# Weighted values of the attention: values as the stationary side in four column tiles

## The chip, the cores and the metric

The kernel runs on one core of a Trainium2 chip, in one launch. The metric is the device time of one execution in microseconds. Three runs of the kernel before took 1446.60, 1447.99 and 1448.91 us; the median is 1447.99. All numbers are fp32 (or fp32r, the one-pass form that TensorE takes for some operands).

## The reference, cut to what matters

64 images of 2 x 104 x 104 pixels become 169 tokens of 128 features each; then come one attention layer and one layer of eight experts that choose their tokens, each with a residual and a norm. The change touches only the last product of the attention:

```
logits = logits_s - pdist2 * pscale[None, :, None, None]
attn = jax.nn.softmax(logits, axis=-1)                  # 8 heads, 169 x 169
out_s = jnp.einsum('bhij,bhjd->bhid', attn, v_s)        # 16 values a head
out_s = out_s.transpose(0, 2, 1, 3).reshape(b, l, c)
out = out_s @ wo + bo
```

The kernel doesn't divide the weights by their sum. It takes exponentials of the logits less their row's maximum, appends a column of ones to each head's values, so that the product gives the weighted values and the sum of the weights at once, and divides afterwards.

## The kernel before, in words

The program has two stages. `tower_tokens` makes tokens and attention, image by image; `experts` routes and runs the experts and the last norm. Only the first one changes.

**The pipeline of the first stage.** Every engine has its own program, written out by hand: a `body` that does one step for each of several images at once, each at another stage. In body i, `last` finishes image i (output projection, residual, norm), `att` is image a = i+1 (scores the other way round, exponentials, weighted values), `score` is b = i+2 (scores and their maxima), `proj` is p = i+3 (queries and keys), `tok` is c = i+4 (tokens). A loop runs four bodies a round. Engines meet at semaphores alone; each engine works through its list in order, so an instruction that waits holds up all that stand behind it on that engine.

**Layout.** The 169 tokens of an image are padded to TP = 170 and cut into two halves of HT = 85. Eight heads are two groups G of four heads g. `pT[85, G, g, k, 170]` holds the exponentials with the key token on the partitions (k is the half of the keys) and the query token along the row; `va[85, parity, k, head, 17]` holds 16 values and a one a head. PSUM bank `b5` serves in turn the values' projection (L430), the queries' projection (L449) and the weighted values.

**The weighted values.** `values(G, t)` (L412 to L420) makes them for one group of heads and one half t of the queries: for each of four heads and two halves of the keys a product whose stationary side is a piece of `pT` (85 x 85) and whose moving side is 17 columns of `va`; the result stands with the query token on the partitions. It is called four times a body: `values(0, 0)`, `values(0, 1)`, `values(1, 0)` and `values(1, 1)`, between other work of TensorE. One fp32 product appears in the trace as two loads of weights and two matmuls ("passes"); one of fp32r, like the scores L365 and L380 and the spreads L389, as one of each. Transposes by TensorE (L465, L477, L522, L529) are one pass each too.

**Around it.** In the order of TensorE's body: scores the other way round L365 (four rounds of four heads, each followed by ScalarE's exponentials L554), a body's small products, the first two value blocks around the scores L380 of the next image, three versions of the convolution L396, the spread of the queries L389, the third value block, the transposes of normed tokens L522 and of the maxima L529, the spread of the keys L389, the fourth value block. VectorE's body ends so: maxima L698, token norm, h2, split maxima L772 to L776, a cast of the turned maxima into the query operand (L779, which the next body's L365 waits for), then reciprocal L785 and scaling L788 of the weighted values, which wait for the last block. ScalarE's: key copy L593, query operands L560, tokens L598, key operands L560.

These lines say what the last block releases:

```
            if att:

                dve.wait_ge(s_pv, 2 * a + 2)
                ov = b5[0:HT, 0:2 * HEADS * (DH + 1)].rearrange("p (t h d) -> p t h d", t=2, d=DH + 1)
                V.reciprocal(oinv[:], ov[:, :, :, DH]).then_inc(s_oi, 1)
```

Of the kernel before, what the change touches and what calls it, by code (L numbers as in the profile page):

```python
# [8 lines left out]
ACT = mybir.ActivationFunctionType  # L9
# [9 lines left out]
TOK = GRID * GRID  # L19
# [4 lines left out]
KP = CH * PATCH * PATCH  # L24
E = 128
HEADS, DH, PP = 8, 16, 12
HT = (TOK + 1) // 2
TP = 2 * HT
# [16 lines left out]
MAX_ROW = 96  # L45
# [10 lines left out]
def i_par(r, ahead):  # L56

    return (r + ahead) % 2
# [7 lines left out]
def tower_tokens(nc, ctx, A, h2_dram, lg_dram):  # L66


    def sb(name, shape, dt=F32):
        return ctx.enter_context(nc.sbuf_tensor(name, shape, dt))  # L70

    def sem(name):
        return ctx.enter_context(nc.semaphore(name))
# [58 lines left out]
    kop = sb("kop", [KP, 2, 4, 2 * TP], F32R)  # L132
    ksq = sb("ksq", [KP, 2, TP])
    kbrow = sb("kbrow", [1, 2, KP])
    va = sb("va", [HT, 2, 2, HEADS, DH + 1])
    mx = sb("smax", [HT, 2, HEADS])
    mhi = sb("mhi", [HT, 2, HEADS], F32R)
    mp = sb("mp", [HT, 2, KP])
    pT = sb("pT", [HT, 2, 4, 2, TP])
    oinv = sb("oinv", [HT, 2, HEADS])  # L140
    o = sb("o", [HT, 2, E])
    oT = sb("oT", [KP, TP])
# [52 lines left out]
    s_ST = sem("s_scoresT")  # L195
    s_e = sem("s_exp")
    s_pv = sem("s_pv")
    s_oi = sem("s_oinv")
    s_on = sem("s_o")
    s_ot = sem("s_o_turned")  # L200
# [10 lines left out]
    def w(eng, s, v):  # L211

        if isinstance(v, int) and v <= 0:
            return
        eng.wait_ge(s, v)
# [60 lines left out]

    @block.gpsimd
    def _(pool):
        fills = ((gx[:, :, :, TOK:TP], 0.0), (yT[:, :, TOK:TP], 0.0), (mp[:, :, 0:MAX_ROW], 0.0), (mp[:, :, MAX_ROW:KP], 1.0), (va[:, :, :, :, DH:DH + 1], 1.0),
                 (mhalf[:], -0.5), (mv[:], 1.0), (ones[:], 1.0 / E), (npix[:], 1.0 / NPIX),  # L280
                 (spread[:].bitcast(F32), 0.0))
        assert len(fills) == FILLS
        for t, v in fills:
            nc.gpsimd.memset(t, v).then_inc(s_fill, 1)
        pool.wait_ge(s_fill, FILLS)
        pool.wait_ge(s_ct, 16)

        def gamma(i, q, r):

            pool.wait_ge(s_ld[r], (q + 1) * 16)  # L290
            w(pool, s_cv, i - 1)
            o = gx[:, r % 2, :, 0:TOK].rearrange("p v (a b) -> p v a b", b=GRID)
            px = xz[:, bass.ds(i * XZ, TOK)].rearrange("p (a b) -> p a b", b=GRID)
            pz = xz[:, bass.ds(i * XZ + TOK, ZT)].rearrange("p (a b) -> p a b", b=ZG)
            gm = gam[:].rearrange("p v (a b) -> p v a b", b=GRID)
            nc.gpsimd.tensor_tensor(o[:, 0], px, gm[:, 0], ALU.mult)
            for v, (dy, dx) in enumerate(((1, 0), (1, 1), (0, 0), (0, 1))):
                ins = nc.gpsimd.tensor_tensor(o[:, v + 1], pz[:, dy:dy + GRID, dx:dx + GRID], gm[:, v + 1], ALU.mult)  # L298
            ins.then_inc(s_gx, 1)

        def body(q, r):
            last, att, score, proj, tok, more, sums, devs = stages(q, r)
            i = q * UN + r
            if more:
                gamma(i + 5, q + 1 + (r + 1) // UN, (r + 1) % UN)
            if tok or last:
                pool.wait_ge(s_nb, 3 * (i + 4) + 3)
                nc.gpsimd.tensor_tensor(rs[:], ve[:], mhalf[0:HT, :], ALU.pow).then_inc(s_nr, 1)  # L308
            if devs:
                pool.wait_ge(s_iv, 2 * (q + 3))  # L310
                nc.gpsimd.tensor_tensor(istd[:], ivar[:], mhalf[:], ALU.pow).then_inc(s_is, 1)

        pipeline(pool, body)

    @block.tensor
    def _(pe):
# [25 lines left out]
        def half(t):  # L342
            return slice(t * HT, t * HT + HT)

        def body(q, r):
# [63 lines left out]
                pe.wait_ge(s_qc, 2 * p + n + 1)  # L409
                to_operand(n, s_rk, 2, khi, klo)  # L410

            def values(G, t):  # L412

                for h in range(4 * G, 4 * G + 4):
                    for k in range(2):
                        n = HT - k
                        at = (t * HEADS + h) * (DH + 1)
                        ins = mm(b5[0:HT, at:at + DH + 1], pT[0:n, G, h % 4, k, half(t)], va[0:n, i_par(r, 1), k, h, :],  # L418
                                 start=(k == 0), stop=(k == 1))
                return ins  # L420

            if att:
                scoresT(0)
# [69 lines left out]
            if att:  # L493
                pe.wait_ge(s_e, 4 * a + 2)
                if proj:
                    pe.wait_ge(s_ql, p + 1)
                elif score:
                    pe.wait_ge(s_ve, b + 1)
                values(0, 0)
            if score:  # L500
                scores(2)
                scores(3)
            if att:
                values(0, 1).then_inc(s_pv, 1)
            if more:
                pe.wait_ge(s_gx, c + 2)

# [6 lines left out]
                spread_q(1)  # L514
            if att:
                pe.wait_ge(s_e, 4 * a + 4)
                values(1, 0)
            if tok:
                pe.wait_ge(s_x, c + 1)
                w(pe, s_h2, i + 1 if last else 0)  # L520
# [11 lines left out]
                spread_k(0)  # L532
                spread_k(1)
            if att:
                values(1, 1).then_inc(s_pv, 1)

        pipeline(pe, body)

    @block.scalar
    def _(act):  # L540
        act.wait_ge(s_set, SETUP)
        act.wait_ge(s_fill, FILLS)
        activation = nc.scalar.activation

        def body(q, r):
            last, att, score, proj, tok, more, sums, devs = stages(q, r)
            i = q * UN + r
            a, b, p, c = i + 1, i + 2, i + 3, i + 4

            def exponentials(n):  # L550
                G, t = n // 2, n % 2
                act.wait_ge(s_ST, 4 * a + n + 1)
                w(act, s_pv, 2 * a - 1 + G)
                activation(pT[:, G, :, t, :].rearrange("p (u g) c -> p u g c", u=2),  # L554
                           ring[n % 2][0:HT, :, 0:2 * TP].rearrange("p u (g c) -> p u g c", g=2), ACT.Exp).then_inc(s_e, 1)

            def operand(to, spread_done, copied, n):

                act.wait_ge(spread_done, 2 * p + n + 1)
                activation(to[:, i_par(r, 3), 2 * n:2 * n + 2, :], ring[n % 2][:, :, 0:2 * TP], ACT.Copy).then_inc(copied, 1)  # L560

            if att:
                exponentials(0)
            if last:
                act.wait_ge(s_ot, i + 1)
                activation(oT[:], b7[:, 0:TP], ACT.Copy).then_inc(s_oT, 1)
            if att:
                exponentials(1)
            if proj:
                act.wait_ge(s_q, p + 1)  # L570
                w(act, s_rq, 2 * p)
                for G in range(2):
                    ins = activation(qhi[:, G, :], b5[:, G * TP:G * TP + TP], ACT.Identity, bias=qbias[:, G:G + 1])
                ins.then_inc(s_qh, 1)
                act.wait_ge(s_k, p + 1)
                w(act, s_kk, p)
                for G in range(2):
                    ins = activation(ksq[:, G, :], b6[:, G * TP:G * TP + TP], ACT.Square, bias=kbias[:, G:G + 1])
                ins.then_inc(s_sq, 1)
            if last:  # L580
                act.wait_ge(s_sb, i + 1)
                w(act, s_h2, i)
                activation(lraw[:], b4[0:HT, 0:2 * NEXP], ACT.Copy).then_inc(s_lr, 1)
            if devs:
                act.wait_ge(s_stp, q + 3)
                activation(stat[:].rearrange("p a b -> p (a b)"), b4[:, 2 * NEXP:2 * NEXP + 8], ACT.Copy).then_inc(s_st, 1)  # L586
            if att:
                exponentials(2)
                exponentials(3)
            if proj:  # L590
                act.wait_ge(s_kk, p + 1)
                w(act, s_rk, 2 * p)
                activation(khi[:], b6[:, 0:2 * TP].rearrange("p (g c) -> p g c", g=2), ACT.Copy).then_inc(s_kh, 1)  # L593
                operand(qop, s_rq, s_qc, 0)
                operand(qop, s_rq, s_qc, 1)
            if tok:
                act.wait_ge(s_xt, c + 1)
                activation(xT[:, i_par(r, 4), :], b7[:, 0:TP], ACT.Copy).then_inc(s_xT, 1)  # L598
            if proj:
                operand(kop, s_rk, s_kc, 0)  # L600
                operand(kop, s_rk, s_kc, 1)

        pipeline(act, body)

    @block.vector
    def _(dve):
# [72 lines left out]
        def body(q, r):  # L679
# [100 lines left out]
                              b6[MAX_ROW:KP, 0:TP].unsqueeze(1).to_broadcast([KP - MAX_ROW, HEADS, TP])).then_inc(s_q2, 1)  # L780
            if att:

                dve.wait_ge(s_pv, 2 * a + 2)
                ov = b5[0:HT, 0:2 * HEADS * (DH + 1)].rearrange("p (t h d) -> p t h d", t=2, d=DH + 1)
                V.reciprocal(oinv[:], ov[:, :, :, DH]).then_inc(s_oi, 1)  # L785
                dve.wait_ge(s_oi, a + 1)
                w(dve, s_ot, a)
                V.tensor_tensor(o[:].rearrange("p t (h d) -> p t h d", d=DH), ov[:, :, :, 0:DH],  # L788
                                oinv[:].unsqueeze(3).to_broadcast([HT, 2, HEADS, DH]), ALU.mult).then_inc(s_on, 1)
# [770 lines left out]
```

## Time and profile before

| | |
|---|---|
| runs, median of 3 | 1447.99 us (1446.60 to 1448.91) |
| span of the profiled execution | 1445.5 us |
| first stage, body after body | from about 50 us to some way into 1000 to 1050 us |
| TensorE busy in the span | 1202.2 us, 83% |
| VectorE, ScalarE, GpSimdE busy | 956.2, 610.6, 431.0 us |
| granted TensorE clock, mean | 0.894 |

The profiled execution's own time is its span, 1445.5 us from the first to the last instruction; a run's time is some 2.5 us longer, for what lies around it. Busy times are unions of the records of an engine. The records of matmuls overlap, because the next begins while the one before drains; so the cost of a matmul in a row of matmuls is read from the start of one to the start of the next, not from its own length. In the profile's rows an instruction is named by its line, its engine (PE is TensorE, PEld its weight loader, DVE VectorE, ACT ScalarE, POOL GpSimdE), its operation and its tiles, "out<-in"; a matmul's shape is given as the stationary side (rows*columns) and the moving one.

### The profile page before, as it was taken

The numbers are of one execution on the slowest core, as the hardware profiler recorded it, in microseconds if no ns is written. First come the engines' busy times: TensorE is split into PE (matmuls) and PEld (weight loads), VectorE is DVE, ScalarE is ACT, GpSimd is POOL, SyncE is SP. The second block draws the span as 40 slices with busy tenths as digits, with TensorE's granted clock in tenths as the row PEclk, the third lists the DMA queues.
The fourth block names the chain that finished last, engine by engine and source line by source line (L and its number), as shares of the span: only waits on it lengthen the run. The fifth ranks groups of instructions, "written<-read, shape, count | busy, mean of one in ns | idle before, by whom it ended". The sixth has DMA issues, their size and how long they took to land. (4 is left out here: it accounts for less than half of the span.)

```text
span 1445.5 us, 31766 instructions
## 1 busy us (share of the span) xinstructions
PE 1202.2 (83%) x10805; PEld 1150.5 (80%) x10805; DVE 956.2 (66%) x3126; ACT 610.6 (42%) x1217; POOL 431.0 (30%) x563
## 2 busy tenths in 40 slices
PE   5999999999999999999999999999801158777700
PEld 4999999999999999999999999999701146565500
DVE  4677777787777777777787777677447744432325
ACT  0554554554555554554555554455200023223207
POOL 3322122122213212122222213210000037777755
PEclk8999999999999999999999999999655579889955
DMA  4000000000000000000100100000070003333345
GB/s 135 1 7 27 8 26 6 27 26 8 26 5 26 21 12 27 6 26 5 28 26 5 28 5 8 7 7 7 9 239 19 0 23 68 53 54 51 50 110 220
DMA packets 55302, 52.16 MB, mean 36 GB/s; under 512 B 18783, under 2 KB 50464, under 8 KB 55000
## 3 DMA queue, kind: packets, MB, share of 16 engines
q1 hardware_dynamic: 43992, 43.17, 9.9%
q0 software_dynamic: 11264, 8.40, 4.4%
q8 instruction: 26, 0.43, 0.1%
q14 instruction: 20, 0.16, 0.0%
HBM read 35.58 MB, written 21.50 MB: 39 GB/s over the span
## 5 line engine op out<-in xcount | busy, mean ns | idle before, releaser
L418 PEld LDWEIGHTS bank<-va,pT 85*85 85x85 f32 (+1 forms) x4096 | 346.2, 157 | 0.4
L418 PE MATMUL bank<-va,pT 85*85 85x17 f32 (+1 forms) x4096 | 342.1, 226 | 0.0
L308 POOL TENSOR_TENSOR rs<-ve,mhalf 85x4 f32<-85x4 f32 x68 | 68.2, 1003 | 791.1 <-DVE ve L677 791.1
L698 DVE TENSOR_REDUCE smax<-ring 85x4 f32<-85x676 f32 x256 | 207.5, 850 | 36.5 <-PE ring L380 36.4
L554 ACT ACTIVATE pT<-ring 85x680 f32<-85x680 f32 x256 | 187.2, 732 | 84.9 <-PE ring L365 83.1
L560 ACT ACTIVATE qop<-ring 128x680 fp32r<-128x680 f32 x128 | 88.8, 736 | 237.5 <-PE ring L389 237.3
L779 DVE CAST qop<-bank 32x1360 fp32r<-32x1360 f32 x64 | 101.1, 1580 | 93.6 <-PE bank L529 93.6
L396 PE MATMUL bank<-gx,tokpack 128*128 128x170 f32 x640 | 142.8, 342 | 1.7 <-ACT stat L586 1.7
L380 PE MATMUL ring<-kop,qop 128*85 128x170 f32 x1024 | 131.5, 261 | 0.1
L365 PE MATMUL ring<-qop,kop 128*85 128x170 f32 x1024 | 128.1, 258 | 0.8 <-DVE qop L779 0.4
L298 POOL TENSOR_TENSOR gx<-xz,tokpack 128x169 f32<-128x169 f32 x256 | 124.5, 516 | 0.0
L1071 POOL DMA_INDIRECT acc_rows<-yw,sidx x64 | 103.3, 1613 | 36.1 <-issue 27.0
L1053 POOL DMA_INDIRECT xg<-h_rows,idx x64 | 64.4, 1007 | 140.6 <-issue 132.7
L380 PEld LDWEIGHTS ring<-kop,qop 128*85 128x85 f32 x1024 | 104.4, 154 | 0.4 <-ACT pT L554 0.3
L396 PEld LDWEIGHTS bank<-gx,tokpack 128*128 128x128 f32 x640 | 102.9, 204 | 1.9 <-issue 1.8
L365 PEld LDWEIGHTS ring<-qop,kop 128*85 128x85 f32 x1024 | 101.0, 156 | 1.5 <-DVE qop L779 0.9
L560 ACT ACTIVATE kop<-ring 128x680 fp32r<-128x680 f32 x128 | 87.4, 734 | 32.7 <-PE ring L389 32.7
L1156 PE MATMUL bH<-xgT,w 128*128 128x512 f32 x128 | 75.5, 675 | 27.9 <-DVE xgT L1387 27.9
L389 PE MATMUL ring<-qhi,spread 128*128 128x340 f32 x256 | 96.5, 380 | 0.0
L1207 ACT ACTIVATE hT<-bH,b1e 128x512 f32<-128x512 f32 x64 | 44.0, 687 | 122.8 <-PE bH L1156 121.9
L1166 PEld LDWEIGHTS bO<-w,hT 128*128 128x128 f32 x512 | 72.8, 207 | 27.9 <-issue 27.9
L389 PE MATMUL ring<-qlo,spread 128*128 128x340 f32 x256 | 87.2, 345 | 0.0
(208 smaller groups left out, 2270.3 us busy)
## 6 DMA issues: line engine op xcount, KB each, us to landing
xz<-in_xz SPq DMA_DIRECT2D x64, 182.5 KB, 2.7
acc_rows<-h_rows SPq DMA_DIRECT2D x1, 5408.0 KB, 21.0
fin<-acc_rows SPq DMA_DIRECT2D x7, 768.0 KB, 5.8
out_tokens<-fout SPq DMA_DIRECT2D x7, 768.0 KB, 3.4
w<-in_W SPq DMA_DIRECT2D x16, 256.0 KB, 3.2
h_rows<-h SPq DMA_DIRECT2D x64, 42.5 KB
h_rows<-h SPq DMA_DIRECT2D x64, 42.0 KB
tokpack<-in_tokpack SPq DMA_DIRECT2D x1, 1165.0 KB, 6.9
```

Source lines behind the costliest of these rows:

```text
L298: ins = nc.gpsimd.tensor_tensor(o[:, v + 1], pz[:, dy:dy + GRID, dx:dx + GRID], gm[:, v + 1], ALU.mult)
L365: ins = mm(ring[n % 2][0:HT, g // 2, g % 2 * TP:g % 2 * TP + TP], kop[:, i_par(r, 1), g, G * TP + t * HT:G * TP + t * HT + HT], qop[:, i_p ...
L380: ins = mm(ring[n % 2][0:HT, g // 2, g % 2 * TP:g % 2 * TP + TP], qop[:, i_par(r, 2), g, G * TP + t * HT:G * TP + t * HT + HT], kop[:, i_p ...
L389: ins = mm(ring[n % 2][:, u, 0:2 * TP], spread[:, first + k, 2 * n + u, :], part[:].rearrange("p g c -> p (g c)"), start=(k == 0), stop=(k ...
L396: ins = mm(b4[:, 0:TP], wt[:, v, :], gx[:, par, v, :], start=(v == 0), stop=(v == VER - 1))
L418: ins = mm(b5[0:HT, at:at + DH + 1], pT[0:n, G, h % 4, k, half(t)], va[0:n, i_par(r, 1), k, h, :], start=(k == 0), stop=(k == 1))
L554: activation(pT[:, G, :, t, :].rearrange("p (u g) c -> p u g c", u=2), ring[n % 2][0:HT, :, 0:2 * TP].rearrange("p u (g c) -> p u g c", g= ...
L560: activation(to[:, i_par(r, 3), 2 * n:2 * n + 2, :], ring[n % 2][:, :, 0:2 * TP], ACT.Copy).then_inc(copied, 1)
L698: V.tensor_reduce(mx[:, t, 4 * G:4 * G + 4].rearrange("p (u g) -> p u g", u=2), ring[n % 2][0:HT, :, 0:2 * TP].rearrange("p u (g c) -> p u ...
L779: V.tensor_copy(qop[MAX_ROW:KP, i_par(r, 2)].rearrange("p g (k c) -> p (g k) c", k=2), b6[MAX_ROW:KP, 0:TP].unsqueeze(1).to_broadcast([KP ...
L1071: nc.gpsimd.indirect_dma_start(out=acc_dram, in_=yw[:, 1 - u, k, :], in_offset=None, out_offset=bass.IndirectOffsetOnAxis(ap=sidx[:, 1 - u ...
L1156: mm(bH[f % 3][:], w1[:, p, f * 128:(f + 1) * 128], xgT[:, u, :], start=True, stop=True).then_inc(s_h, 1)
```

## The change

The sides of the product are exchanged. The stationary side is now `va` of one head, padded from 17 to 32 columns (the fill of ones now covers columns 16 to 31), and the moving side is `pT` of that head with all 170 query tokens. Head g of a group writes to partitions 32g to 32g+31 of `b5`, so that the four heads of a group have four column tiles of TensorE. `values` is called twice a body in place of four times, where `values(0, 0)` and `values(1, 0)` stood. The result has the head's values on the partitions; ScalarE copies it to a new tile `ou` in SBUF, and four transposes at the end of TensorE's body turn it back into `b5`, where VectorE reads it with 32 columns a head in place of 17.

```
-    va = sb("va", [HT, 2, 2, HEADS, DH + 1])
+    va = sb("va", [HT, 2, 2, HEADS, 32])
+    ou = sb("ou", [KP, 2, TP])
...
-            def values(G, t):
-
-                for h in range(4 * G, 4 * G + 4):
-                    for k in range(2):
-                        n = HT - k
-                        at = (t * HEADS + h) * (DH + 1)
-                        ins = mm(b5[0:HT, at:at + DH + 1], pT[0:n, G, h % 4, k, half(t)], va[0:n, i_par(r, 1), k, h, :],
-                                 start=(k == 0), stop=(k == 1))
-                return ins
+            def values(G):
+
+                for k in range(2):
+                    n = HT - k
+                    for g in range(4):
+                        ins = mm(b5[32 * g:32 * g + 32, G * TP:G * TP + TP], va[0:n, i_par(r, 1), k, 4 * G + g, :],
+                                 pT[0:n, G, g, k, :], start=(k == 0), stop=(k == 1))
+                ins.then_inc(s_pv, 1)
+
+            def values_by_token():
+
+                pe.wait_ge(s_ou, a + 1)
+                for t in range(2):
+                    for G in range(2):
+                        ins = nc.tensor.transpose(b5[0:HT, (2 * t + G) * KP:(2 * t + G + 1) * KP], ou[:, G, half(t)], ident[:])
+                ins.then_inc(s_ob, 1)
...
-                values(0, 0)
+                values(0)
...
-            if att:
-                values(0, 1).then_inc(s_pv, 1)
...
-                values(1, 0)
+                values(1)
...
-                values(1, 1).then_inc(s_pv, 1)
+                values_by_token()
...
+            if att:
+                act.wait_ge(s_pv, 2 * a + 2)
+                w(act, s_ob, a)
+                activation(ou[:], b5[:, 0:2 * TP].rearrange("p (g c) -> p g c", g=2), ACT.Copy).then_inc(s_ou, 1)
...
-                dve.wait_ge(s_pv, 2 * a + 2)
-                ov = b5[0:HT, 0:2 * HEADS * (DH + 1)].rearrange("p (t h d) -> p t h d", t=2, d=DH + 1)
+                dve.wait_ge(s_ob, a + 1)
+                ov = b5[0:HT, :].rearrange("p (t h d) -> p t h d", t=2, d=32)
```

Line numbers shift by 3 to 20 lines in the changed kernel. On TensorE, in the middle of a body, before: L418 are the value blocks (eight products each, "out<-in" and the result's shape), L380 the scores, L396 the convolution.

```order
L365 MATMUL ring<-qop,kop 85x170 x4
L418 MATMUL bank<-va,pT 85x17 x8
L380 MATMUL ring<-kop,qop 85x170 x8
L418 MATMUL bank<-va,pT 85x17 x8
L506 REGISTER_ALU
L396 MATMUL bank<-gx,tokpack 128x170 x3
```

The same place now, with L420 the value block, L383 the scores and L399 the convolution:

```order
L368 MATMUL ring<-qop,kop 85x170 x4
L420 MATMUL bank<-pT,va 32x170 x8
L383 MATMUL ring<-kop,qop 85x170 x8
L514 REGISTER_ALU
L399 MATMUL bank<-gx,tokpack 128x170 x3
```

The second block is gone, and the first one's eight products are 32 x 170. On TensorE, from the transposes at the end of a body into the next body, before:

```order
L529 MATMUL bank<-pack,mp 128x85 x2
L409 REGISTER_ALU
L389 MATMUL ring<-khi,spread 128x340
L389 MATMUL ring<-klo,spread 128x340
...
L389 MATMUL ring<-khi,spread 128x340
L389 MATMUL ring<-klo,spread 128x340
L418 MATMUL bank<-va,pT 85x17 x8
L359 ISA
L365 MATMUL ring<-qop,kop 85x170 x8
```

The same place now; L537 are the transposes of the maxima, L392 the spread of the keys, L429 the new transposes:

```order
L537 MATMUL bank<-pack,mp 128x85 x2
L412 REGISTER_ALU
L392 MATMUL ring<-khi,spread 128x340
L392 MATMUL ring<-klo,spread 128x340
...
L392 MATMUL ring<-khi,spread 128x340
L392 MATMUL ring<-klo,spread 128x340
L429 MATMUL bank<-pack,ou 85x128 x4
L362 ISA
L368 MATMUL ring<-qop,kop 85x170 x8
```

Four transposes stand in the place of the fourth block. On ScalarE, at the end of a body, now: L601 was L593, L568 was L560, L610 was L598, and L607 is the new copy.

```order
L601 ACTIVATE khi<-bank 128x340
L568 ACTIVATE qop<-ring 128x680 x2
L607 ACTIVATE ou<-bank 128x340
L610 ACTIVATE xT<-bank 128x170
L568 ACTIVATE kop<-ring 128x680 x2
```

The copy stands behind the query operands and ahead of the tokens' copy and the key operands.

## Rows read from the trace of the kernel before

**Rows 1.** The page's first part: busy us (share of span) by engine

```profile
PE 1202.2 (83%) x10805; PEld 1150.5 (80%) x10805; DVE 956.2 (66%) x3126; ACT 610.6 (42%) x1217; POOL 431.0 (30%) x563
```

**Rows 2.** Windows: from:to, length, busy us by engine, granted clock, DMA

```profile
50.00:100.00 50.00, 49.55 (x461) 48.82 (x460) 34.40 (x102) 25.35 (x49) 11.05 (x19) 0.93 0.02 5
100.00:200.00 100.00, 100.00 (x993) 99.60 (x992) 77.76 (x240) 53.07 (x108) 22.21 (x38) 0.98 0.08 21
...
300.00:400.00 100.00, 100.00 (x962) 99.73 (x962) 74.34 (x231) 50.61 (x101) 22.12 (x38) 0.95 0.08 20
400.00:500.00 100.00, 100.00 (x1014) 99.79 (x1012) 79.03 (x244) 52.52 (x107) 25.48 (x44) 1.00 0.05 13
```

**Rows 3.** Timeline of TensorE, one body: start us, us, what

```profile
501.23 0.31 PE L529 MATMUL bank<-pack,mp 85*128 85x85 f32 x2
...
502.65 1.32 PE L418 MATMUL bank<-va,pT 85*85 85x17 f32 x16
503.82 0.86 PE L365 MATMUL ring<-qop,kop 128*85 128x170 f32 x8
...
506.39 0.74 PE L449 MATMUL bank<-xT,pack 128*128 128x170 f32 x4
...
507.90 0.38 PE L465 MATMUL bank<-pack,yT 128*85 128x128 f32 x2
...
509.88 1.32 PE L418 MATMUL bank<-va,pT 85*85 85x17 f32 x16
511.05 0.86 PE L380 MATMUL ring<-kop,qop 128*85 128x170 f32 x8
511.74 1.32 PE L418 MATMUL bank<-va,pT 85*85 85x17 f32 x16
512.91 1.11 PE L396 MATMUL bank<-gx,tokpack 128*128 128x170 f32 x6
...
515.10 1.32 PE L418 MATMUL bank<-va,pT 85*85 85x17 f32 x16
...
516.45 0.24 PE L529 MATMUL bank<-pack,mp 85*128 85x85 f32 x1
```

**Rows 4.** Groups of instructions, 400 to 600 us: busy us, mean ns

```profile
L418 PE MATMUL bank<-va,pT 84*85 84x17 f32 x416 | 63.1, 228 | 0.0
...
L449 PE MATMUL bank<-xT,pack 128*128 128x170 f32 x53 | 9.9, 307 | 0.0
...
L465 PE MATMUL bank<-pack,yT 128*85 128x128 f32 x28 | 5.3, 273 | 0.0
```

**Rows 5.** Timeline of the weight loader in the setup

```profile
11.53 0.92 PEld L332 LDWEIGHTS bank<-kbrow,row 1*128 1x128 f32 x4 [1.00 <-DVE kbrow L642]
12.68 1.07 PEld L338 LDWEIGHTS bank<-tokpack 128*128 128x128 f32 x4 [0.22 <-issue]
```

**Rows 6.** One line's instructions, L338: ns min/median/max, first and last start

```profile
L338 PE MATMUL bank<-tokpack x20: 304/435/649, 12.7 to 17.0; 128*128 128x169 f32 x20
```

**Rows 7.** Timeline of VectorE in that body; idle before in brackets

```profile
501.58 1.58 DVE L779 CAST qop<-bank 32x1360 fp32r<-32x1360 f32 x1 [0.91 <-PE bank L529]
...
511.62 1.63 DVE L698 TENSOR_REDUCE smax<-ring 85x4 f32<-85x676 f32 x2 [0.55 <-PE ring L380]
...
515.38 0.16 DVE L776 TENSOR_TENSOR mp<-smax,mhi 85x16 f32<-85x16 f32 x1
```

**Rows 8.** Timeline of ScalarE in that body

```profile
501.43 0.31 ACT L598 ACTIVATE xT<-bank 128x170 f32<-128x170 f32 x1 [0.60 <-PE bank L522]
502.23 1.36 ACT L560 ACTIVATE kop<-ring 128x680 fp32r<-128x680 f32 x2 [0.49 <-PE ring L389]
...
510.71 0.44 ACT L593 ACTIVATE khi<-bank 128x340 fp32r<-128x340 f32 x1
```

**Rows 9.** Windows just before and in one fall of the clock

```profile
336.65:340.07 3.42, 3.42 (x46) 3.42 (x45) 2.78 (x13) 1.36 (x3) 1.88 (x4) 1.00 0.00 0
340.07:343.48 3.41, 3.41 (x14) 3.41 (x14) 2.45 (x10) 0.39 (x1) 1.45 (x4) 0.50 0.03 8
```

More of the change, by code:

```diff
@@ L197, in tower_tokens @@
     s_pv = sem("s_pv")
+    s_ou = sem("s_weighted_values_copied")
+    s_ob = sem("s_weighted_values_turned")
     s_oi = sem("s_oinv")
@@ L278, in _ @@
     def _(pool):
-        fills = ((gx[:, :, :, TOK:TP], 0.0), (yT[:, :, TOK:TP], 0.0), (mp[:, :, 0:MAX_ROW], 0.0), (mp[:, :, MAX_ROW:KP], 1.0), (va[:, :, :, :, DH:DH + 1], 1.0),
+        fills = ((gx[:, :, :, TOK:TP], 0.0), (yT[:, :, TOK:TP], 0.0), (mp[:, :, 0:MAX_ROW], 0.0), (mp[:, :, MAX_ROW:KP], 1.0), (va[:, :, :, :, DH:32], 1.0),
                  (mhalf[:], -0.5), (mv[:], 1.0), (ones[:], 1.0 / E), (npix[:], 1.0 / NPIX),
```

## The prediction

> **What bounds the kernel now.** I read the page first. Its first two parts [rows 1] show TensorE busy 83% of the 1445.5 us span, VectorE 66%, ScalarE 42%; the share is an average over two stages, so the windows come next. In [rows 2] the first stage, which holds the change, fills TensorE: 100.00 of 100 us, with the weight loader, while VectorE has 79.03 and ScalarE 52.52. There the time is the sum of what TensorE issues. The timeline of one body [rows 3] prices each item, start to next start: a body runs from the transposes L529 at 501.23 to the same at 516.45, 15.22 us, 64 images long. In it stand four value blocks L418 of 16 passes, 502.65 to 503.82, 509.88 to 511.05 and 511.74 to 512.91, and a fourth of the same 1.32 us at 515.10: 1.17 us each, 4.68 us a body, 31%. A block's pass is 17 columns long and takes 1.17/16 = 0.073 us; it loads 85 columns of weights, and with so short a stream it is the load that sets the pace.
>
> **What goes, what comes.** One fp32 product is two passes (eight products, 16 passes). The change drops the four blocks, 4.68 us a body, and puts in two of 8 products, again 16 passes each, in which 170 columns stream and only 32 are loaded. The price of a 170-column fp32 pass is in the trace: L449 has 4 passes in 0.74 us [rows 3], the last of which takes 307 ns [rows 4], so (0.74 - 0.307)/3 = 0.144 us. In the same way a 128-column fp32 transpose, L465, costs 0.38 - 0.273 = 0.109 us; the four new ones make 0.44 us.
>
> What the trace before does not show is whether two column tiles stream at the same time. One after the other, a block is 16 x 0.144 = 2.30 us. If tiles overlap, the order matters: the two passes of one product share a tile and follow each other, so only the second pass of one product can lie beside the first of the next. Then each product takes one slot: 0.144 us, plus the load of the next tile where that can't be done earlier, 32 columns at 0.073/85 us a column, 0.028 us. So 8 x 0.172 = 1.38 us (1.15 without the loads). If all four tiles ran together, 2 x 2 slots of 0.144 are left, 0.58 us. The ends are 0.58 and 2.30. I take 1.38: products in order, tiles side by side.
>
> **Changing the tile.** Each block goes into a 32-column tile and out again, four changes a body. The nearest row is in the setup [rows 5]: L332 has one contraction row, and the load of L338 that follows waits 0.22 us for nothing but "issue". In steady work the loader has no such idle time, 99.79 of 100 us busy [rows 2]. L338's passes take 304 to 649 ns there, 435 in the middle [rows 6], so this is a stretch at about half the clock: at the full one the wait is 0.11 if all of it scales and 0.22 if none does. No row shows a column tile, so the ends are 0 and 0.22. I take 0.15, the scaled wait with some of the issue left unscaled. The Trainium skill says in TensorEngine Tiling (Array Packing), Key Properties, that changing the tiling mode drains TensorE; the row agrees with it. By that rule the four changes cost 4 x 0.15 x 64 = 38 us in all, without it nothing.
>
> A new block is then 1.38 + 2 x 0.15 = 1.68 us. TensorE's own sum a body: -4.68 + 2 x 1.68 + 0.44 = -0.88 us.
>
> **What is late next.** (1) L529 turns the maxima, VectorE casts them into the query operand (L779), and the next body's first scores wait for it. The cast starts at 501.58 and takes 1.58 [rows 7]: done 1.93 us after L529's start; with a hand-over of 0.1 (an estimate, a little over the 0.073 of a weight load) scores can start at 503.26. They start at 503.82 now, 0.56 us of cover. With the last block gone and the transposes in, they would be reached at 503.82 - 1.17 + 0.44 = 503.09: a wait of 0.17. Behind it stands all of TensorE's queue. (2) The second four scores need the second key copy, which ScalarE ends at 502.23 + 1.36 = 503.59 [rows 8], so 503.69 against 503.26 + 0.35: 0.08 more. (3) The maxima chain. VectorE starts the second pair of maxima 0.57 us after the scores L380 (511.05, 511.62) and has the split maxima at 515.38 + 0.16 = 515.54, 4.49 us after [rows 7]; L529 can't run before 4.59. TensorE takes 5.40 us for that way now (511.05 to 516.45) and 5.40 - 1.17 - 1.17 + 1.68 = 4.74 after. That fits, with 0.15 to spare; of a shorter block the rest would be lost in waiting. (4) ScalarE's new copy has 128 x 340 elements as L593, 0.44 us [rows 8]. It comes when the second block ends, in the 0.60 and 0.49 us that ScalarE idles before L598 and the key copies; L598 slips by some 0.4 us, the key copies don't. The transposes ask for it 1.6 us after the block (the rows from L522 to the end of the key spread), so I cost it at nothing; without the cover 0.44 us would stand before them.
>
> So -0.88 + 0.17 + 0.08 = -0.63 us a body, x 64 = -40 us.
>
> **The clock.** The granted clock is 0.93, 0.98 and three times 0.95 in five windows of the stage ([rows 2]; 600 to 700 and 900 to 1000 stand like 300 to 400): 0.07 x 50 + 0.02 x 100 + 3 x 0.05 x 100 = 20 us are lost at half clock. The fall shown in [rows 9] comes after a stretch of two value blocks with only scores between them, and in it 14 passes run where 46 did. The three falls in 300 to 400 cost (1014 - 962)/1014 of 100 us (against 400 to 500), 1.7 us each. After the change one block stands there and its passes stream ten times as many columns, if on a quarter of the array. All 20 us may come back or none; the change takes away what precedes the falls only in part, so I take half, -10 us.
>
> Forecast: 1445.5 - 40 - 10 = 1395.5 us of span; the runs' median is 2.5 us above the span, so 1398.
>
> **Rivals.**
> *Serial tiles* (slower). The column tiles don't overlap, or what is built doesn't use them. A block is 2.30 + 0.30 = 2.60 us: -4.68 + 5.20 + 0.44 + 0.25 = +1.21 a body, +77 us, 1525; without drains +0.61, +39, 1487. It decides from the pace of a pass: with drains and waits the change breaks even at (4.68 - 0.44 - 0.25)/2 = 2.00 a block, 1.70 without drains, 0.106 us a pass. Every single 170-column fp32 pass in the trace is above that (0.144); for it speaks also that weight loads pace the old blocks and nothing of 17 columns can be seen to overlap. Against it: the old passes overlap as far as their loads let them, so passes do not wait for each other's ends (0.227 us each at a pace of 0.073).
> *Four abreast.* All four tiles stream together: block 0.58 + 0.30 = 0.88, -4.68 + 1.76 + 0.44 = -2.48; but L529 is then reached 3.94 us after the scores and waits 0.65 for the maxima, and 0.25 as before: -1.58 a body, -101 us, 1337 with the clock's half. The Trainium skill, TensorE: Matmul & The Clock Gate, The mechanism, lets tiles start some 4 ns apart, in order of issue. Two passes for one tile in a row speak against four abreast.
> *Falls in every body* (slower). The blocks use a quarter of the columns, and the clock falls once a body: 64 x 1.7 - 20 = +89 on -40, 1497. It decides from some 35 falls instead of the dozen now. For it: the fall shown comes after the thinnest stretch. Against: that stretch gets shorter.
>
> **How the numbers follow.** Overlap in order 0.55, serial 0.28, four abreast 0.09, falls 0.05, a mixture that cancels 0.03. About 0.2% (3 us) is what a measurement can tell from no change. Overlap and four abreast give faster, 0.62 after 0.02 off for drains dearer than any row here; serial and falls slower, 0.33; within 0.2% 0.05. The likeliest case's own range is 1344 (no drains, no load gaps, all falls gone: block 1.15, waits 0.38 + 0.25, -1.31 a body, -20 for the clock) to 1426 (drains of 0.22, clock as before: -0.35 a body). The range that should hold the time 8 times in 10 takes in the serial case too: 1345 to 1528. Left out are most of four abreast and serial with drains of 0.22.
>
> **What would show it.** In one body of the new profile: blocks of 16 passes from 1.4 to 1.8 us to the next start (2.3 or more: serial; under 1: abreast); loader idle before and after each block, by "issue"; a short wait of the first scores for the cast, none for ScalarE's copy; a body of 14.6 us; fewer windows under 1.00. I am wrong if passes of one block start 0.144 us apart throughout, if ScalarE's copy is waited for, or if the clock falls in each body.

## The result, and the profile after

The changed kernel takes 1326.21 us (median of 4 runs, 1324.89 to 1326.44) against 1448.36 (4 runs, 1446.6 to 1448.91): the ratio is 0.9156 [0.9143, 0.9169], 122 us less. The prediction was 1398 with a range of 1345 to 1528. It had the direction right, the size was missed, and the time lies below the range.

The first part of the page after, as [rows 1]: busy us (share of the span), by engine.

```profile
span 1324.5 us, 28283 instructions
PE 1048.5 (79%) x9013; PEld 910.0 (69%) x9013; DVE 955.1 (72%) x3126; ACT 645.4 (49%) x1281; POOL 431.5 (33%) x563
```

The weight loader lost its work (32 columns a pass instead of 85), and VectorE does in a shorter span what it did before. Where the time left is told by the last transposes of the maxima, which end the stage that holds the change. The line L529 of the kernel before (ns min/median/max, then the first and last start):

```profile
L529 PE MATMUL bank<-pack,mp x128: 237/237/295, 49.1 to 1025.4; 85*128 85x85 f32 x128
```

The same transposes after, L537:

```profile
L537 PE MATMUL bank<-pack,mp x128: 237/246/296, 48.3 to 909.5; 85*128 85x85 f32 x128
```

The stage ends 115.9 us earlier, the span 121.0. The other 5 us are in the second stage, which the change does not touch; no run here was made for them.

The windows after, with the columns of [rows 2]:

```profile
50.00:100.00 50.00, 48.97 (x464) 43.87 (x464) 42.23 (x131) 31.66 (x64) 13.64 (x24) 1.00 0.02 5
100.00:200.00 100.00, 95.81 (x920) 85.14 (x918) 86.72 (x266) 63.42 (x127) 26.47 (x46) 1.00 0.09 23
300.00:400.00 100.00, 96.15 (x930) 85.86 (x929) 87.25 (x272) 63.70 (x129) 25.63 (x44) 1.00 0.08 21
400.00:500.00 100.00, 96.27 (x924) 85.64 (x923) 87.04 (x267) 62.94 (x125) 28.92 (x50) 1.00 0.06 14
500.00:600.00 100.00, 96.48 (x905) 86.50 (x906) 85.35 (x263) 62.38 (x123) 24.72 (x44) 0.98 0.08 22
```

Two things are new. TensorE no longer fills the stage: some 4 of 100 us it waits. And the granted clock is full but for one window: by the clock's records 12 falls of 3.4 us in this stage became one, 41 us at half clock became 3.4.

One body of the timeline of TensorE after, which answers to [rows 3] (its repeated key and query spreads left out; in brackets the idle time before a row, and what ended it):

```profile
515.20 0.34 PE L530 MATMUL bank<-pack,x 85*128 85x85 f32 x2 [0.28 <-DVE h L778]
515.47 0.37 PE L537 MATMUL bank<-pack,mp 85*128 85x85 f32 x2
...
516.94 0.60 PE L429 MATMUL bank<-pack,ou 128*85 128x128 f32 x4
517.59 0.91 PE L368 MATMUL ring<-qop,kop 128*85 128x170 f32 x8
518.34 0.48 PE L399 MATMUL bank<-gx,tokpack 128*128 128x170 f32 x2
...
522.41 0.53 PE L368 MATMUL ring<-qop,kop 128*85 128x170 f32 x4
522.77 0.77 PE L498 MATMUL bank<-ksq,selk 128*128 128x170 f32 x4
523.26 0.60 PE L368 MATMUL ring<-qop,kop 128*85 128x170 f32 x4
523.80 0.79 PE L420 MATMUL bank<-pT,va 85*32 85x170 f32 x16
524.51 0.88 PE L383 MATMUL ring<-kop,qop 128*85 128x170 f32 x8
525.23 1.06 PE L399 MATMUL bank<-gx,tokpack 128*128 128x170 f32 x6
...
527.60 0.79 PE L420 MATMUL bank<-pT,va 85*32 85x170 f32 x16
528.66 0.34 PE L530 MATMUL bank<-pack,x 85*128 85x85 f32 x2 [0.27 <-DVE h L778]
528.93 0.37 PE L537 MATMUL bank<-pack,mp 85*128 85x85 f32 x2
```

From L537 to L537 the body is 13.46 us, 1.76 less than before. A value block, 16 passes of 170 columns, takes 0.71 us to the next start (523.80 to 524.51). Its passes ask for 16 x 0.144 = 2.30 us, so they do not run one behind another. In a window 0.03 us wide near the start of a block (510.45 to 510.48) the trace has four of them at once:

```profile
510.32 0.35 PE L420 MATMUL bank<-pT,va 85*32 85x170 f32 x4
```

The body's difference, start by start against [rows 3]: four old blocks -4.68; two new ones +1.42; transposes L429 +0.44, their four passes at the price that the prediction worked out; into the tile +0.11 (523.26 to 523.80 is 0.54, before it was 0.43) and about +0.10 at the second block; the scores' wait +0.26 (516.94 to 517.59 is 0.21 more than 0.44, and the scores take 0.75 instead of 0.70); +0.14 in the query spread, where the loader waits for the maxima; +0.34 before L530 and some 0.1 behind it for VectorE. That makes -1.77, against the -1.76 measured.

Every fourth body is longer, 14.49 us. There VectorE's operation that scales the router's logits, 85 x 16 elements, takes 1.01 us instead of 0.18. VectorE after, in such a body (before the change L763 took 0.16 to 0.66, 0.31 in the middle):

```profile
498.66 1.01 DVE L775 TENSOR_TENSOR lg<-lraw,rs 85x16 f32<-85x16 f32 x1
499.60 0.72 DVE L778 TENSOR_SCALAR h<-bank,mv,rs 85x128 f32<-85x128 f32 x2
```

TensorE's timeline there shows who waits:

```profile
500.46 0.34 PE L530 MATMUL bank<-pack,x 85*128 85x85 f32 x2 [1.11 <-DVE h L778]
```

And GpSimdE is working at that moment (498.18 to 500.10). In these bodies it has one operation more ahead of its five products, L314 of 1.00 us, and so the products come later, and L775 waits through two of them; in the others it meets about the end of one and takes 0.16 to 0.23 us.

```profile
496.70 1.00 POOL L314 TENSOR_TENSOR istd<-ivar,mhalf 128x4 f32<-128x4 f32 x1
...
498.18 1.92 POOL L301 TENSOR_TENSOR gx<-xz,tokpack 128x169 f32<-128x169 f32 x4
```

Not all of the 1.01 us by which a fourth body is longer is new: before the change it was 0.21 longer (15.44 against 15.23).

Over 56 bodies (the fifth to the sixtieth, from the starts of L529 and L537) the mean went from 15.57 to 13.76 us: 1.81 x 64 = 116 us, the stage's whole gain. The clock's part of it is about 19, (41.0 - 3.4)/2; the other 97 are the bodies.

### The profile page after: what moved, and what is told of

Read it like the earlier page. It is cut to its first block and busy times, and to the rows that moved or that the text cites. A ratio compares the mean times of both kernels' runs of the same rounds, so it can differ in the third digit from the quotient of the medians.

```text
span 1324.5 us, 28283 instructions
## 1 busy us (share of the span) xinstructions
PE 1048.5 (79%) x9013; PEld 910.0 (69%) x9013; DVE 955.1 (72%) x3126; ACT 645.4 (49%) x1281; POOL 431.5 (33%) x563
## 5 line engine op out<-in xcount | busy, mean ns | idle before, releaser
L568 ACT ACTIVATE qop<-ring 128x680 fp32r<-128x680 f32 x128 | 94.0, 738 | 126.4 <-PE ring L392 125.2
L368 PE MATMUL ring<-qop,kop 128*85 128x170 f32 x1024 | 133.2, 263 | 3.6 <-DVE qop L791 1.6
L399 PE MATMUL bank<-gx,tokpack 128*128 128x170 f32 x640 | 131.6, 321 | 1.7 <-ACT stat L594 1.7
L383 PE MATMUL ring<-kop,qop 128*85 128x170 f32 x1024 | 132.5, 261 | 0.1
L301 POOL TENSOR_TENSOR gx<-xz,tokpack 128x169 f32<-128x169 f32 x256 | 124.9, 518 | 0.0
L368 PEld LDWEIGHTS ring<-qop,kop 128*85 128x85 f32 x1024 | 104.2, 156 | 17.9 <-ACT kop L568 12.8
L383 PEld LDWEIGHTS ring<-kop,qop 128*85 128x85 f32 x1024 | 103.7, 153 | 17.3 <-issue 16.9
L568 ACT ACTIVATE kop<-ring 128x680 fp32r<-128x680 f32 x128 | 87.6, 735 | 41.9 <-PE ring L392 41.9
L420 PE MATMUL bank<-pT,va 85*32 85x170 f32 (+1 forms) x2048 | 101.5, 316 | 0.0
L399 PEld LDWEIGHTS bank<-gx,tokpack 128*128 128x128 f32 x640 | 96.7, 193 | 1.9 <-issue 1.8
L392 PE MATMUL ring<-qhi,spread 128*128 128x340 f32 x256 | 93.5, 369 | 1.4 <-DVE smax L710 1.4
L392 PE MATMUL ring<-khi,spread 128*128 128x340 f32 x256 | 85.9, 341 | 0.1
L392 PE MATMUL ring<-klo,spread 128*128 128x340 f32 x256 | 80.8, 321 | 0.0
```

The source lines that it names most:

```text
L368: ins = mm(ring[n % 2][0:HT, g // 2, g % 2 * TP:g % 2 * TP + TP], kop[:, i_par(r, 1), g, G * TP + t * HT:G * TP + t * HT + HT], qop[:, i_p ...
L383: ins = mm(ring[n % 2][0:HT, g // 2, g % 2 * TP:g % 2 * TP + TP], qop[:, i_par(r, 2), g, G * TP + t * HT:G * TP + t * HT + HT], kop[:, i_p ...
L392: ins = mm(ring[n % 2][:, u, 0:2 * TP], spread[:, first + k, 2 * n + u, :], part[:].rearrange("p g c -> p (g c)"), start=(k == 0), stop=(k ...
L399: ins = mm(b4[:, 0:TP], wt[:, v, :], gx[:, par, v, :], start=(v == 0), stop=(v == VER - 1))
L420: ins = mm(b5[32 * g:32 * g + 32, G * TP:G * TP + TP], va[0:n, i_par(r, 1), k, 4 * G + g, :], pT[0:n, G, g, k, :], start=(k == 0), stop=(k ...
```

## The experiments

**k_inner: four products of one tile in a row.** If the order of the program matters, four passes of one tile that follow each other must hold up the next tile's.

```diff
-                for k in range(2):
-                    n = HT - k
-                    for g in range(4):
+                for g in range(4):
+                    for k in range(2):
+                        n = HT - k
```

> The changed kernel with the two loops of a value block exchanged: the two products of one head (and so four passes of one column tile) follow each other. Theory 1 (tiles run abreast because the passes that follow each other in the queue belong to four different tiles; order matters): 16 passes with an overlap only from head to head, about 13 slots of 0.146 us, a block of 1.9 to 2.2 us in place of 0.72, a body 2 us or more longer, time 1430 to 1500. Theory 2 (TensorE starts a pass as soon as its tile is free, whatever the order in the program): block 0.72, time 1326 within 4.

1328.64 us, ratio 0.9159 [0.9141, 0.9178], not to be told from the changed kernel. Its TensorE timeline at the block:

```profile
510.17 0.81 PE L420 MATMUL bank<-pT,va 85*32 85x170 f32 x16
510.90 0.87 PE L383 MATMUL ring<-kop,qop 128*85 128x170 f32 x8
```

In a window 0.02 us wide after its start (510.30 to 510.32) it has

```profile
510.17 0.37 PE L420 MATMUL bank<-pT,va 85*32 85x170 f32 x4
```

The block is 0.73 us, with four passes side by side as before. So the order in the program does not set the pace. Which record belongs to which product the trace does not tell; but the first four passes are all for one tile, and one behind another they would take 4 x 0.144 = 0.58 us, nearly the whole block (the next run shows that passes in one tile do queue). So passes of other tiles must start ahead of those that wait for their own.

**one_tile_extra: the same passes, all in one tile.** Eight further products a block, whose results nobody reads, all write one column tile.

```diff
+                for k in range(2):
+                    n = HT - k
+                    for g in range(4):
+                        ins = mm(b5[0:32, 2 * TP:3 * TP], va[0:n, i_par(r, 1), k, 4 * G + g, :],
+                                 pT[0:n, G, g, k, :], start=True, stop=True, skip_group_check=True)
```

> The changed kernel with eight products more in each block, the same ones again, but all into column tile 0 (a part of the bank that nobody reads). Theory (the gain comes from four tiles side by side): the extra 16 passes stand one behind the other at 0.144 us, the block grows from 0.72 to about 3.0 us, a body from 13.5 to some 17, time 1540 to 1600. Rival (a pass with 32 columns of weights is cheap by itself): the block grows by 0.6, time under 1400.

1580.94 us in one run. TensorE's timeline, L420 the block as it is and L425 the further products:

```profile
515.93 0.79 PE L420 MATMUL bank<-pT,va 85*32 85x170 f32 x16
516.53 2.47 PE L425 MATMUL bank<-pT,va 85*32 85x170 f32 x16
518.93 0.87 PE L383 MATMUL ring<-kop,qop 128*85 128x170 f32 x8
```

In four tiles 16 passes take 0.60 us; in one they take 2.40 to the next start, some 0.1 for leaving the tile included: the pace of 0.144 a pass that the prediction had for serial tiles. So of the 0.71 of a block 0.60 are its passes and 0.11 the way out of the tiles. The factor of nearly four comes from the tiles, not from the smaller weights, which both have.

**before_wide: the kernel before, with streams of 32 columns.** It tells the clock from the tiles: the old blocks stay, the values are padded from 17 to 32 columns.

```diff
-                        at = (t * HEADS + h) * (DH + 1)
+                        at = (t * HEADS + h) * 32
```

(Not shown: `va` gets 32 columns a head, filled with ones, and VectorE reads the results 32 columns apart, as in the changed kernel.)

> The kernel before with its values padded to 32 columns: each pass of a value block streams 32 columns in place of 17, still less than its weight load of 85, so the pace of 0.073 us stays. Theory (the clock's falls come from how little the blocks stream): falls go from about a dozen to two or fewer in the first stage, time about 1430. Rival (they come from the blocks' length or their place, whatever streams): a dozen falls, time 1448 within 4.

1428.86 us, ratio 0.9853 [0.9834, 0.9872]. Its windows:

```profile
100.00:200.00 100.00, 100.00 (x1012) 99.55 (x1010) 79.34 (x245) 52.02 (x106) 25.60 (x44) 1.00 0.08 21
300.00:400.00 100.00, 100.00 (x1017) 99.70 (x1015) 79.14 (x247) 52.76 (x107) 25.57 (x44) 1.00 0.08 20
```

and in the timeline of TensorE its block:

```profile
302.32 1.33 PE L418 MATMUL bank<-va,pT 85*85 85x32 f32 x16
```

The block takes as long as with 17 columns (1.32 in [rows 3]), TensorE is as full as in [rows 2], a body is still 15.23 us, and no fall is left in the stage: 20 us come back by wider streams alone. So all 20 us of the falls hung on the blocks being 17 columns wide. The changed kernel, without them, gets back 19 of the 20; one fall is left there.

**lg_late: the slow operation moved.** The scaling of the logits goes behind the split maxima on VectorE, with a semaphore of its own for its two readers.

```diff
-                dve.wait_ge(s_lr, i + 1)
-                V.tensor_tensor(lg[:, r], lraw[:].rearrange("p (t e) -> p t e", t=2),
-                                rs[:, 2:4].unsqueeze(2).to_broadcast([HT, 2, NEXP]), ALU.mult)
...
+            if last:
+                dve.wait_ge(s_lr, i + 1)
+                V.tensor_tensor(lg[:, r], lraw[:].rearrange("p (t e) -> p t e", t=2),
+                                rs[:, 2:4].unsqueeze(2).to_broadcast([HT, 2, NEXP]), ALU.mult).then_inc(s_lg, 1)
```

> The changed kernel with one short operation of VectorE (the logits' scaling, 0.17 to 0.23 us in most bodies and 1.01 in every fourth) moved behind the split maxima, with a semaphore of its own. Theory (a body is now bound by VectorE's way from the second maxima over the token norms to the split maxima): ordinary bodies 13.48 to about 13.3, every fourth 14.49 to about 13.65, time about 1305. Rival (TensorE's own sum bounds the body): 1326 within 4.

1316.30 us, ratio 0.9081 [0.9063, 0.9099]: half of what was expected. Bodies are 13.38 us, every fourth 14.03. VectorE in a fourth body:

```profile
494.69 0.38 DVE L783 CAST mhi<-smax 85x16 fp32r<-85x16 f32 x1
495.10 0.43 DVE L786 COPY mp<-mhi 85x16 f32<-85x16 f32 x1
```

In other bodies these take 0.16 and 0.17. So 0.48 us of delay, over half of what L775 had, went over to what stands there now; that part belongs to the moment, not to the operation.

**pool_wait: GpSimdE's products held back.** One wait lets GpSimdE's five products of an image (L299 and L301) start only when VectorE has the split maxima of the body before.

```diff
+            w(pool, s_ms, i - 3)
```

> The changed kernel in which GpSimdE starts its five products for the next image's tokens only when the split maxima of the body before are done, some 2.5 us later; they are used 10 us later. Theory (VectorE's logits' scaling of 1.01 us in every fourth body stands against a GpSimdE product of two SBUF operands): that operation is 0.2 us in every body, every fourth body goes from 14.49 to about 13.7, the others stay at 13.48, time about 1313. Rival (the fourth body is long because of its extra small operations): 1326 within 4.

1314.20 us, ratio 0.9067 [0.9045, 0.9089]. The line over the whole run, ns min/median/max; first pool_wait:

```profile
L776 DVE TENSOR_TENSOR lg<-lraw,rs x64: 158/160/172, 75.4 to 916.3; 85x16 f32<-85x16 f32 x64
```

and the changed kernel:

```profile
L775 DVE TENSOR_TENSOR lg<-lraw,rs x64: 157/182/1009, 73.2 to 928.0; 85x16 f32<-85x16 f32 x64
```

Every fourth body is 13.66 us instead of 14.49, the others stay at 13.47. That GpSimdE's products hold up VectorE is shown: nothing else was moved. They account for 0.83 us of a fourth body; the 0.19 by which it is still longer is like the 0.21 of before the change.

**blocks_together: two tile changes less.** The first value block stands right before the second, so that two of four changes go.

```diff
-                values(0)
...
+                values(0)
                 values(1)
```

> The changed kernel with the first value block moved down to stand right before the second one, so that TensorE changes its tile twice a body in place of four times. Theory (a change into and out of the column tile costs about 0.28 us a block, and the maxima chain bounds the body): the two blocks together take 1.2 to 1.3 us from start to the next start, in place of 2 x 0.72; the second maxima start up to 0.2 us earlier, body shorter by 0.1 to 0.2, time 1313 to 1320. Rival (changes of the tile are free): the two blocks take 1.44 as before.

1326.76 us, ratio 0.9153 [0.9131, 0.9175]: no gain, a miss. TensorE's timeline:

```profile
511.53 0.55 PE L383 MATMUL ring<-kop,qop 128*85 128x170 f32 x4 [0.39 <-ACT pT L562]
...
514.15 1.37 PE L420 MATMUL bank<-pT,va 85*32 85x170 f32 x32
515.51 0.34 PE L530 MATMUL bank<-pack,x 85*128 85x85 f32 x2
```

Both blocks take 1.36 us to the next start where they took 2 x 0.71, and one entry of 0.1 is gone: changes of the tile are not free, but two of them give back 0.16 and not 0.28. And the body stays at 13.48. The scores wait for the exponentials, but the second maxima start right behind the norms' statistics on VectorE, without the idle time that they have there in the changed kernel:

```profile
511.54 0.17 DVE L689 TENSOR_SCALAR ve<-mv 85x4 f32<-85x4 f32 x1
511.64 1.63 DVE L710 TENSOR_REDUCE smax<-ring 85x4 f32<-85x676 f32 x2
```

That is some 0.28 us earlier than in the changed kernel, counted from the statistics. It is lost again in the scaling of the logits, which in ordinary bodies now takes 0.46 to 0.52 us instead of 0.16 to 0.23:

```profile
L775 DVE TENSOR_TENSOR lg<-lraw,rs x64: 160/480/1227, 74.2 to 927.7; 85x16 f32<-85x16 f32 x64
```

It comes earlier into GpSimdE's products: in ordinary bodies these start 1.05 us behind the statistics in both kernels, L775 2.54 us behind them in place of 2.82. What the move is worth with the products out of the way was not run.

So what bounds an ordinary body after the change is no more TensorE's sum, but VectorE's run up to what L530 and L537 wait for; TensorE's way back to the next maxima closes the circle (before the second maxima VectorE idles 0.23 us for TensorE in the changed kernel).

**max_first_lg_late: VectorE's run made shorter.** The split maxima go ahead of the tokens' norms on VectorE, their transposes ahead of the tokens' on TensorE, those of the tokens behind the key spread, ScalarE's copy of them behind the key operands; the scaling goes further back than in lg_late, behind the cast of the turned maxima.

```diff
+                dve.wait_ge(s_m, 4 * b + 4)
+                V.tensor_copy(mhi[:], mx[:]).then_inc(s_mh, 1)
...
-                dve.wait_ge(s_m, 4 * b + 4)
-                V.tensor_copy(mhi[:], mx[:]).then_inc(s_mh, 1)
```

> The changed kernel with the split maxima ahead of the token norms on VectorE, their transposes ahead of those of the tokens on TensorE (these go behind the key spread), and the logits' scaling behind the cast; GpSimdE as it was. Theory (the chain over the maxima bounds the body): the cast starts 0.6 us earlier after the second maxima, body 12.8, every fourth 13.4, time about 1275. Rival (the split maxima then fall into the time of GpSimdE's products and take 0.36 to 0.43 us an operation in place of 0.16): 0.5 to 0.8 of it is lost, body 13.2 or more, time 1305 or more.

1344.25 us, ratio 0.9282 [0.9259, 0.9305]: slower than the changed kernel. The cast over the run:

```profile
L769 DVE CAST mhi<-smax x64: 160/834/1661, 46.8 to 923.7; 85x16 fp32r<-85x16 f32 x64
```

The chain now stands where GpSimdE works in every body, and pays for it in every body (13.84 us, every fourth 14.85). That is the rival, and dearer than it had it: 0.83 us for the cast in the middle, in place of 0.36 to 0.43.

**best: the two together.** max_first_lg_late with the wait of pool_wait.

> max_first_lg_late together with pool_wait. Theory (chain over the maxima, and GpSimdE's products out of its way): body 12.7 to 12.8 in every body, time 1265 to 1275. Rival (TensorE's own sum already bounds the body): no shorter than 13.2, time 1300 or more.

1280.03 us (1279.8 to 1281.18), ratio 0.8834 [0.8813, 0.8854]; 46 us less than the changed kernel, a little short of what was expected. The cast over the run, and then one window, with the columns of [rows 2]:

```profile
L770 DVE CAST mhi<-smax x64: 160/160/172, 48.3 to 861.4; 85x16 fp32r<-85x16 f32 x64
```

```profile
300.00:400.00 100.00, 100.00 (x982) 90.03 (x981) 91.38 (x284) 65.88 (x134) 29.20 (x50) 1.00 0.08 21
```

Bodies are 12.91 us, every fourth 13.11, and TensorE is busy 100.00 of 100 us again: its sum is close to the bound once more. Its loader still waits some 0.16 us a body for the maxima, so VectorE has not quite gone from the path.

## Why the prediction was wrong

- **What bounds the kernel before, and the old blocks' price**: right. TensorE filled the stage, and -4.68 us a body is in the account. (A slip in the price of the transposes, 0.38 - 0.273 = 0.107 and not 0.109, changes nothing: L429 takes 0.44 for its four.)
- **The step that failed**: "the two passes of one product share a tile and follow each other, so only the second pass of one product can lie beside the first of the next". It made the passes of a block 1.38 us. They measured 0.60, four rounds of some 0.15, and a block 0.71 with the way out. I had taken the order of the program for the order of the passes. k_inner shows that it isn't, and one_tile_extra that passes do queue within a tile, at the price given for them. The four-abreast rival had this case, with 0.58 and a chance of 0.09; what I set against it, "two passes for one tile in a row", was the failed step again. The Trainium skill says in TensorE: Matmul & The Clock Gate, The mechanism, that matmuls start and end strictly in program order, without reordering; in k_inner the next four passes of the program were all for one tile, and passes in four tiles ran side by side, so this trace does not go with that, and the measurement decides.
- **Changing the tile**: 0.15 a change, 0.30 a block, was predicted; 0.11 behind a block and 0.10 to 0.11 ahead of it were measured, some 0.22. The bounds of 0 and 0.22 held, and the row from the setup was a good neighbour: scaled whole to the full clock it gives just this 0.11. The Trainium skill's TensorEngine Tiling (Array Packing), Key Properties, has a drain at every switch of the mode: the trace agrees, with these two numbers.
- **The waits**: 0.25 for the scores was predicted (0.17 and 0.08), 0.26 is there (0.21 and 0.05). The loader's row names the key copy L568 as what ended the first wait, which I had put second:

```profile
515.87 1.58 DVE L791 CAST qop<-bank 32x1360 fp32r<-32x1360 f32 x1 [0.46 <-PE bank L537]
516.53 1.37 ACT L568 ACTIVATE kop<-ring 128x680 fp32r<-128x680 f32 x2 [0.64 <-PE ring L392]
517.58 0.75 PEld L368 LDWEIGHTS ring<-qop,kop 128*85 128x85 f32 x8 [0.26 <-ACT kop L568]
```

But the first scores wait for the cast as well as for the first of the two key copies. That copy takes 0.74 and is done at 517.27, the cast at 517.45, 0.13 ahead of the load. In the run best the copy is done 0.40 ahead of the load in place of 0.31, and the load still comes 0.12 behind the cast. So the wait is the cast's, as predicted, with a hand-over of 0.13 in place of 0.1. The maxima chain was to be late by 0.65 with four tiles abreast; about 0.57 is there (0.14 in the query spread, 0.34 before L530, which waits for h, and 0.1 behind it), so mostly ahead of L530 and not of L537. That "the rest would be lost in waiting" was right: in blocks_together TensorE has less to do and the body stays, in lg_late VectorE's order alone makes it shorter.
- **ScalarE's copy**: right, it cost nothing. ScalarE's timeline after:

```profile
514.98 0.45 ACT L607 ACTIVATE ou<-bank 128x340 f32<-128x340 f32 x1
```

It ends at 515.43, the transposes L429 begin at 516.94; no wait for it stands before them.

- **The clock**: a term that was mis-sized. I took half of 20 us for want of a reason; before_wide shows that all of it hung on the thin blocks. The place was named rightly, and the term is 19 and not 10.
- **Not foreseen**: what GpSimdE costs in every fourth body. L763 was longer there in the trace before too, up to 0.66 us, but TensorE's own queue covered it; with VectorE on the path it is paid: 16 x 0.83 = 13 us, of which pool_wait got 12 back.

The rival's own sum, -1.58 a body and 1337, was near by luck, for two reasons that cancel: an ordinary body gained 1.76 and every fourth only 0.95, -1.55 on the mean (15.23 to 13.48, 15.44 to 14.49). With the clock's other half, 10 us, it comes to 1327 against 1326; the 5 us of the second stage are in neither sum.

## What to carry to other kernels

A weight load of 85 columns for a stream of 17 is a bad bargain: make the thin operand the stationary one, put independent products into different column tiles, and count rounds of one pass a tile; of the two orders tried here neither was better. Then ask at once which engine is the next bound, since 0.6 us of each body's gain went there. When a small operation's duration jumps on VectorE, see what GpSimdE does in that moment before moving it, or anything ahead of it (blocks_together lost its gain there): moved alone it gave over half of its delay to the next ones, and only with GpSimdE moved did the shorter order pay.

## What the runs showed of the hardware

- Four column tiles with fp32 passes of 170 columns stream at once: 16 passes in 0.60 us and 0.11 for the way out; in one tile 2.40 with the way out, 3.4 times the 0.71.
- A VectorE operation of 85 x 16 elements takes 0.16 us alone and up to 1.66 beside GpSimdE's products. The Trainium skill has it in SBUF — State Buffer, Who interferes with whom: an operation of VectorE with two inputs in SBUF contends with one of GpSimdE that reads SBUF, and so does one in a mode that takes both ports; the one that comes second waits. The traces agree for the product L775, which has two inputs in SBUF, with 1.01; the cast L769 has one, and its 0.83 in the middle fits the rule only if it runs in such a mode, which no run here shows.
- In the kernel before the granted clock fell 12 times to the lower of its two levels, 1.2 GHz, in a stage in which TensorE shows 100.00 of 100 us busy [rows 2], and not once in the run that streamed 32 columns in the same blocks.
